# Attention: transposition banks that change roles from head to head, TensorE adding one mask in 16, and queries kept tile by tile in DRAM

**Profile.** The page is one execution under the profiler, slowest core; times in us unless marked ns, Lnnn a source line. Parts: engine busy times, 40 slices in busy tenths (PEclk is TensorE's granted clock), DMA queues, the critical chain, the costliest instruction groups (busy, mean ns, idle before and its releaser), DMA issues. The chain is left out here.

```text
span 4300.5 us, 89161 instructions
## 1 busy us (share of the span) xinstructions
PE 4087.6 (95%) x35860; PEld 3233.8 (75%) x35860; DVE 2849.2 (66%) x3673; ACT 2378.4 (55%) x3410; POOL 2249.6 (52%) x923
## 2 busy tenths in 40 slices
PE   6996999999999999999999976999999999999977
PEld 4884777777777777777777765888888888888853
DVE  5664888888888888888888854444334434554436
ACT  3554888888888788887888732322233311221113
POOL 1114898989898898888889601222222111122105
PEclk9998999999999999999999987999999999999978
DMA  6879999999999899998988573000011200211032
GB/s 211 296 286 301 336 343 327 342 327 335 340 335 338 307 332 336 334 342 300 345 329 315 211 230 115 20 20 20 23 37 39 87 20 20 89 37 40 10 112 79
DMA packets 316562, 888.50 MB, mean 207 GB/s; under 512 B 40292, under 2 KB 139620, under 8 KB 246692
## 3 DMA queue, kind: packets, MB, share of 16 engines
q1 hardware_dynamic: 303204, 862.53, 57.2%
q10 hardware_dynamic: 11952, 19.93, 1.4%
q0 software_dynamic: 1168, 3.02, 0.2%
HBM read 776.31 MB, written 109.05 MB: 206 GB/s over the span
## 5 line engine op out<-in xcount | busy, mean ns | idle before, releaser
L634 POOL TENSOR_TENSOR scores<-scores,mask 128x2048 f32<-128x2048 f32 x448 | 1827.7, 4123 | 318.4 <-DMA scores<-in_fside_Bx16xSxS 318.4
L735 DVE CUSTOM_DVE_ANT_0 scores<-ps_s,scores 128x2048 f32<-128x2048 f32 x512 | 1173.3, 2292 | 271.2 <-PE ps_s L649 144.4
L659 PE MATMUL ps_t<-ident,scores 128*128 128x128 f32 x8192 | 1119.2, 280 | 1.8 <-DVE probsT L742 1.8
L659 PEld LDWEIGHTS ps_t<-ident,scores 128*128 128x128 f32 x8192 | 886.7, 141 | 241.2 <-DVE probsT L742 128.4
L761 ACT ACTIVATE scores<-scores,neg_top 128x2048 f32<-128x2048 f32 x512 | 1026.4, 2005 | 40.7 <-DVE neg_top L735 30.9
L1218 ACT ACTIVATE act_out<-up,b 128x512 f32<-128x512 f32 x256 | 176.2, 688 | 986.5 <-PE up L127 986.4
L742 DVE COPY probsT<-ps_t 128x512 f32<-128x512 f32 x1024 | 693.5, 688 | 8.6 <-PE ps_t L659 7.6
L649 PE MATMUL ps_s<-keys,queries 128*128 128x512 f32 x2048 | 651.5, 436 | 49.7 <-DMA keys<-scratch_k 23.0
L768 ACT ACTIVATE probsT<-ps_t 128x512 f32<-128x512 f32 x1024 | 551.7, 589 | 61.9 <-PE ps_t L659 54.0
L693 PE MATMUL ps_pv<-probsT,values 128*32 128x128 f32 x16384 | 556.0, 276 | 0.9 <-DVE probsT L742 0.9
L693 PEld LDWEIGHTS ps_pv<-probsT,values 128*32 128x32 f32 x16384 | 418.6, 109 | 86.8 <-issue 86.6
(11 more groups left out here) (291 smaller groups left out, 5176.3 us busy)
## 6 DMA issues: line engine op xcount, KB each, us to landing
scores<-in_fside_Bx16xSxS SPq DMA_DIRECT2D x512, 1024.0 KB, 6.8
mask<-scratch_mask SPq DMA_DIRECT2D x128, 512.0 KB, 8.2
queries<-scratch_q SPq DMA_DIRECT2D x512, 64.0 KB, 3.5
keys<-scratch_k SPq DMA_DIRECT2D x128, 256.0 KB, 7.5
scratch_q<-parts SPq DMA_DIRECT2D x64, 256.0 KB, 4.4
scratch_k<-parts SPq DMA_DIRECT2D x64, 256.0 KB, 3.0
scratch_mask<-mask_rows SPq DMA_DIRECT2D x32, 512.0 KB, 5.0
x_ffn<-scratch_x SPq DMA_DIRECT2D x16, 1024.0 KB, 5.6
```

What stands on the lines that cost most here:

```text
L634: pool.tensor_tensor(scores[:, n % SLOTS], scores[:, n % SLOTS], mask[:, it % 2], ALU.add).then_inc(masked.sem, 1)
L659: last = pe.transpose(ps_t[:, bank, i * P:(i + 1) * P], scores[:, slot, kt * P:(kt + 1) * P], ident[:])
L735: dve.tensor_tensor_reduce(out=part, in0=ps_s[:], in1=part, scale=-1.0, scalar=-LOW, op0=ALU.add, op1=ALU.min, accum_out=neg_top[:, n % HG ...
```

**Old kernel.**

| What | Before |
| --- | --- |
| time, median of 3 | 4298.19 us |
| profiled execution's own time | 4302.4 us |
| its span | 4300.5 us |
| TensorE matmul busy | 4087.6 us (95%) |
| VectorE busy | 2849.2 us (66%) |
| ScalarE busy | 2378.4 us (55%) |
| GpSimd busy | 2249.6 us (52%) |
| mean granted clock of TensorE | 0.976 |
| DMA share, 800 to 1200 us (attention) | 0.95, at 335 GB/s |

**Task.**

```python
x = _ln(src) * (1.0 + scale) + shift
q = (x @ Wq + bq).reshape(B, S, N_HEAD, HEAD_DIM).transpose(0, 2, 1, 3)
k = (x @ Wk + bk).reshape(B, S, N_HEAD, HEAD_DIM).transpose(0, 2, 1, 3)
v = (x @ Wv + bv).reshape(B, S, N_HEAD, HEAD_DIM).transpose(0, 2, 1, 3)
scores = jnp.einsum('bhqd,bhkd->bhqk', q / math.sqrt(HEAD_DIM), k)
scores = scores + attention_bias
scores = jnp.where(src_mask, -jnp.inf, scores.astype(jnp.float32))
probs = jax.nn.softmax(scores, axis=-1).astype(v.dtype)
ctx = jnp.einsum('bhqk,bhkd->bhqd', probs, v)
...
```

**Patch.** Bank 0 and bank 1 change roles from head to head: an even head puts parts 0 and 3 into bank 0 and part 1 into bank 1, an odd head the other way round. So part 0 of a head goes into the bank that part 1 of the head before had, and the wait for VectorE's last copy moves from before part 0 to before part 1. The waits for the exponential and for ScalarE's last copy move ahead of the scores of the step. TensorE adds the mask in one head of 16, and GpSimd in 15; the unrolled body is 16 heads long. Queries lie in DRAM as (batch, group, tile, high or low, 32 rows, 4 heads, 128 columns), so that a row's four heads are contiguous; each store of q is four transfers of 32 partitions in pieces of 512 bytes.

```diff
-        parts_out = [k.count(f"parts_out{j}", unit=32) for j in range(PD)]
+        parts_out = [k.sem(f"parts_out{j}") for j in range(PD)]
...
+        def stored_at(use):
+
+            return 2 * 16 * ((use + 2) // 2 * (P // HD) + (use + 1) // 2)
...
                         for h in range(2):
-                            sp.dma_start(s["q" if p < KT else "k"][b, p % KT, h, :, cols], parts[:, p % PD, h].bitcast(F32))\
-                              .then_inc(parts_out[p % PD].sem, 16)
+                            if p < KT:
+                                for i in range(P // HD):
+                                    sp.dma_start(s["q"][b, p, n % NCB * TPC:(n % NCB + 1) * TPC, h, :, i].rearrange("t r m -> r t m"),
+                                                 parts[i * HD:(i + 1) * HD, p % PD, h].rearrange("r (t m) -> r t m", m=P).bitcast(F32))\
+                                      .then_inc(parts_out[p % PD], 16)
+                            else:
+                                sp.dma_start(s["k"][b, p % KT, h, :, cols], parts[:, p % PD, h].bitcast(F32))\
+                                  .then_inc(parts_out[p % PD], 16)
...
-    BODY = 2 * HG
+    BODY = 4 * HG
     PV_LAG = 3
     PE_MASKED = 0
+    PE_EVERY = 4 * HG
+    PER_BODY = BODY // SLOTS
...
-    q_v = s["q"].rearrange("b g a (i r) (t m) -> (b g) t a r i m", i=HG, m=P)
+    q_v = s["q"].rearrange("b g t a r i m -> (b g) t a r i m")
...
-            return masked.at(n - n // SLOTS - 1)
+            return masked.at(n - n // PE_EVERY - 1)
+
+        def near(n):
+
+            return n % 2
...
-                    if n % SLOTS == PE_MASKED:
+                    if n % PE_EVERY == PE_MASKED:
                         continue
...
+                def turn_ready(n):
+                    pe.wait_ge(exp_done.sem, exp_done.at(n))
+                    if exists(n - 1, n_heads):
+                        pe.wait_ge(moved_act.sem, moved_act.at(2 * (n - 1) + 1))
+
                 def turn_most(n, slot):
-                    before = exists(n - 1, n_heads)
-                    pe.wait_ge(exp_done.sem, exp_done.at(n))
-                    if before:
+                    turn(n, slot, 0, near(slot))
+                    if exists(n - 1, n_heads):
                         pe.wait_ge(moved_dve.sem, moved_dve.at(2 * (n - 1) + 1))
-                    turn(n, slot, 0, 0)
-                    if before:
-                        pe.wait_ge(moved_act.sem, moved_act.at(2 * (n - 1) + 1))
-                    turn(n, slot, 1, 1)
+                    turn(n, slot, 1, 1 - near(slot))
                     turn(n, slot, 2, 2)
 
                 def turn_last(n, slot):
                     pe.wait_ge(moved_act.sem, moved_act.at(2 * n))
-                    turn(n, slot, 3, 0)
+                    turn(n, slot, 3, near(slot))
...
                 def step(p, s, gp, new_group, pair, body):
+                    if exists(p - 2, n_heads):
+                        turn_ready(p - 2)
                     if exists(p, n_heads):
                         qk(p, s, gp, new_group, pair, body)
...
-                        move(n - 2, 3, 0)
+                        move(n - 2, 3, near(n))
...
+                    bank = near(n) if c == 0 else 1 - near(n)
...
-        "q": scratch("q", (batches, dim // P, 2, P, seq)),
+        "q": scratch("q", (batches, dim // P, seq // P, 2, dim // heads, P * heads // dim, P)),
```

More of the change, by code:

```diff
@@ L261, in _ @@
                 for j in range(PD):
-                    sp.wait_ge(parts_out[j].sem, parts_out[j].at(n_chunks * NQK // PD - 1))
+                    sp.wait_ge(parts_out[j], stored_at(n_chunks * NQK // PD - 1))
             @block.gpsimd
@@ L359, in _ @@
                             act.wait_ge(part_lo.sem, part_lo.at(i - PD))
-                            act.wait_ge(parts_out[p % PD].sem, parts_out[p % PD].at(i // PD - 1))
+                            act.wait_ge(parts_out[p % PD], stored_at(i // PD - 1))
                         bias, by = b_qk[:, p // KT, p % KT:p % KT + 1], q_scale if p < KT else 1.0
@@ L638, in qk @@
                 def qk(n, s, gp, new_group, pair, body):
-                    j, h = s // HG, s % HG
+                    j, h = s // HG % 2, s % HG
+                    use = body * PER_BODY + s // SLOTS
                     if h == 0:
-                        pe.wait_ge(q_in[j].sem, q_in[j].at(body))
+                        pe.wait_ge(q_in[j].sem, q_in[j].at(use))
                     if s == PE_MASKED:
-                        pe.wait_ge(mask_in[j].sem, mask_in[j].at(body))
-                    if new_group and j == 0:
+                        pe.wait_ge(mask_in[j].sem, mask_in[j].at(use))
+                    if new_group and s < HG:
                         pe.wait_ge(k_in[gp][h].sem, k_in[gp][h].at(pair))
@@ L767, in move @@
                     act.wait_ge(turned_act.sem, turned_act.at(2 * n + c))
-                    act.activation(probsT[:, unit(n, c)], ps_t[:, c].rearrange("p (i m) -> p i m", m=P), ACT.Copy).then_inc(moved_act.sem, 1)
+                    act.activation(probsT[:, unit(n, c)], ps_t[:, bank].rearrange("p (i m) -> p i m", m=P), ACT.Copy).then_inc(moved_act.sem, 1)
                 def context(n):
```

**Outcome.** Slower: a run takes 1.3% more time than it did.

The changed kernel takes 4353.32 us (median; 4341.71 to 4370.62) against 4298.24 us before: the ratio is 1.0132, 95% interval 1.0108 to 1.0156. It is slower by 55 us, where 58 us less had been forecast. The profiled execution took 4354.47 us.

The account below looks back on a forecast made before the run. TensorE was taken to set the attention's pace, with GpSimd's masks capping the gain at about 76 us; 76 - 15 (late bias tiles) - 3 (q stores) = 58 us less, 4240 us, range 4212 to 4282 us.

Parts of the forecast that it names:

- The wait of the weight loads: Attention: new banks let a head's first transposition start before VectorE's last copy; 0.26 us a head, at most some 130 us.
- the mask's 27 us: Attention: the change takes 32 of the 64 mask additions from TensorE, 32 x 0.85 = 27 us.
- the prediction's cap of 76 us: Attention: GpSimd adding 15 masks of 16 takes 62 us against 64.3 us, capping the whole gain at about 76 us.
- The 15 us taken off for late bias tiles: Attention: bias tiles that land late hit a GpSimd without slack; 15 us off the gain.
- The stores of q: Projections: 192 more transfers, 83 us more issue time, nearly all hidden behind TensorE; 3 us allowed.
- The strongest way to the other side: Projections: SyncE falls behind, ScalarE waits for buffers, GpSimd, late after key loads, gives back TensorE's gain; 4320 us, slower 0.06.

**Why the prediction was wrong.**

**The main cause was left out of the sum: the loop body of TensorE became twice as long.** A head is the work for one of 16 attention heads and one tile of 128 queries; the attention has 512 of them. To let TensorE add one mask in 16 heads, the change unrolls the loop body from 8 to 16 heads (the inner loop goes over the bodies of a group of 64 heads, the outer loop over pairs of groups). The prediction counted what TensorE does in a head, and not how its instructions reach it, so that this term stood at nothing. With the body of 16 put alone into the kernel before, the time rose from 4304 to 4434 us, ratio 1.0296. With the changed kernel's inner loop written out, so that no inner jump is left, it fell from 4353 to 4266 us, ratio to before 0.9903. Both fit the trace of the changed kernel: at 11 of the 16 jumps back of the inner loop TensorE stood still for 3.4 to 8.9 us, 65.9 us in all, and the heads behind these stalls took 23.7 us more than their 4.75 us each, with TensorE's clock granted at 0.50 behind each of the 11, after 1.00 before them. That makes 89.6 us, beside the 87 us by the medians (98 us by the ratios to the kernel before).

The amount of instructions fetched is not it: between 400 and 2300 us there were 193 packets of 16.4 KB with the loop and 202 written out, and only with the loop did TensorE wait at inner jumps. In order, the fetches kept ahead of the work: the written-out kernel has two long waits on instructions, 7.3 us in all, both at the outer loop. Behind a jump to code that is not held TensorE waited for the fetch, while the DMA engines were over nine tenths busy with the bias; how much of a wait is due to their load no run here tells. In the kernel before, a body of eight heads is jumped back to 48 times without such a wait, and 57 packets were fetched in the same stretch. The Trainium skill says in "Runtime: NRT & Kernel Launch", section "Instruction fetch mechanics", that TensorE's instruction memory holds 128 KiB, is refilled in blocks of 16 KiB, and that a taken branch to a page that is not there waits for a DMA fetch; the trace agrees on the blocks and the wait, with packets of 16.4 KB and 4.75 us at one such jump; the 128 KiB no run here shows. The same section of the Trainium skill also speaks of a window of two pages; here the changed kernel fetched 7 packets for 16 heads between 728 and 795 us, so that a body of eight heads is about 3.5 of them by estimate, and it was jumped back to without a stall: more than two are kept.

The kernel before had shown the price. In its timeline of TensorE these are the only long waits on "issue" behind the start of the attention:

```profile
1416.14 0.79 PE L649 MATMUL ps_s<-keys,queries 128*128 128x512 f32 x1 [4.80 <-issue]
...
1938.10 0.79 PE L649 MATMUL ps_s<-keys,queries 128*128 128x512 f32 x1 [4.67 <-issue]
```

They lie 522 us apart, the length of a pair of groups: they are the two jumps back of the outer loop, whose body is far longer. A change that puts 16 jumps under that price risks 16 x 4.8 = 77 us.

**The wait of the weight loads was taken for time of the path.** The prediction read 0.26 us a head, up to 130 us in all, from weight loads that waited for VectorE's copies. TensorE's matmuls were running on meanwhile. In the kernel before, the matmuls of these transpositions have no idle time before them between 1000 and 1150 us (the 0.0 at the end of the row), where the weight loads wait 9.7 us for VectorE:

```profile
L659 PE MATMUL ps_t<-ident,scores 128*128 128x128 f32 x599 | 81.8, 279 | 0.0
```

The new banks (the PSUM banks of the transposition that change roles from head to head) and the earlier waits brought a head from 3.91 to 3.83 us, 0.08 us, and alone took the kernel from 4304 to 4270 us (ratio 0.9924, 0.9907 to 0.9941). The direction was right, the size over three times too large: 0.08 x 512 = 41 us where up to 130 had been allowed. With the mask's 27 us that is 68 us, less than the prediction's cap of 76 us. What is left of a head has no gap: from the scores to the next scores TensorE goes through 1.01 + 1.40 + 1.01 + 0.41 us.

**The gain from the mask was at most there in part.** The step from 4.75 to 3.83 us for 32 heads is 29 us of TensorE's time, near the 27 us of the prediction. With the inner loop written out, TensorE adding one mask of 16 instead of one of eight changed the median from 4280 to 4266 us, the intervals hardly apart, but the attention of the two profiled executions took 2073.1 us with one of 16 and 2069.3 us with one of eight: the gain in time is not shown. With one of 16 GpSimd either added masks (1826.5 of 1900 us) or waited for bias tiles (81.2 us), and VectorE's waits for it rose from 16.5 to 47.8 us. This supports the cap by GpSimd that the prediction set, without showing it: with 34 us from the banks the whole gain reached 38 us where 76 had been taken as the cap. The 15 us taken off for late bias tiles have no run of their own.

**The stores of q cost more than allowed where they are made, and nothing measurable in the whole.** The prediction allowed 3 us for 192 more transfers. ScalarE waited 18.5 us for them, and the attention began 12.7 us later in the changed kernel than in the kernel before. With the new banks and a body of eight heads it began 7.3 us later with the new layout of q than with the old one; yet these two kernels took 4268.88 and 4270.2 us, no difference that can be measured.

**The strongest way to the other side named the wrong mechanism.** It put 4320 us on SyncE, which makes ScalarE wait for its buffers in the projections, and on GpSimd. ScalarE's wait did come, with the 18.5 us, but the new layout cost no measurable time in the whole. GpSimd carries the same 15 masks of 16 in the written-out kernel, which at 4266 us is faster than before.

Open: five of the 16 inner jumps of the changed kernel, all in the second group of a pair, passed without a long stall, and between 795 and 905 us, where two of the five lie, the queue of TensorE's instructions fetched nothing, while with the longer body alone every jump stalled. The 16-head body may lie just at the limit of what is held; that was not tried.

**What to carry to other kernels.**

Before a loop body is made longer, look at what the jumps of the loops that are already there cost: a wait on "issue" on the first instruction of a body is its price, here 2.6 to 10.4 us with the DMA engines over nine tenths busy, and at most of these jumps the clock was lower behind it. A body that is held was free to jump back to (eight heads); one that is not was better written out in order (16 heads, 4353 to 4266 us), and the count of instruction packets told the two loops apart (57 with eight heads, 193 and 219 with 16). A wait of weight loads counts as a possible gain only where the matmuls have a gap too.

**What the runs showed of the hardware.**

- Doubling TensorE's loop body from 8 to 16 heads with no other change cost 130 us in 4304, by 18 waits at jumps and 93.6 us of idle time at them, and more behind them.
- After 4.75 us of idling TensorE came back at a granted clock of 0.50, so that the next head took 7.08 instead of 4.75 us: 2.33 us on top of the stall itself. Behind the 11 stalls at inner jumps it was 23.7 us on top of 65.9 us.
- About 200 packets of 16.4 KB of code, fetched in order during the attention, cost no time that is shown clear of noise: with the inner loop of eight heads written out the kernel took 4280 us, with the same loop kept 4269 us, and the attention of the profiled executions 2069.3 us in both.
